# Gate weights and gate groups moved forward, identity transposes ahead of x, last block in halves

## The diff under test

It does five things. The weights wg are requested right behind wv, and the loads of chunks 4 to 7 wait for the first half of wg in place of the second half of wv. The four gate groups of superblock 0 are computed before the transposes of chunk 4 and the q groups of superblock 1, and ScalarE's, VectorE's and GpSimd's programs and the banks follow that order; chunk 8 is normalised by the path of the first eight. TensorE transposes the identity 112, 16 and 8 times ahead of and between its first pieces of work. Chunk 1 is normalised in two halves by ScalarE and VectorE. The last block of the second stage is computed in two halves of 256 columns, each with its own counts, tanh, products, residual sum (on VectorE) and store.

```diff
+    NX0 = min(9, NCH)
+    NL, HW = NB - 1, FH // 2
-    GORDER = ([(0, kind, i) for kind in "qkv" for i in range(4)]
-              + [(0, "g", 0), (0, "g", 1)] + [(1, "q", i) for i in range(4)]
-              + [(0, "g", 2), (0, "g", 3)]
+    GORDER = ([(0, kind, i) for kind in KINDS for i in range(4)]
+              + [(1, "q", i) for i in range(4)]
...
-    GBANK0 = (0, 1, 2, 4, 5, 6, 7, 0, 1, 2, 4, 5, 6, 4, 0, 1, 2, 7, 5, 6)
+    GBANK0 = (0, 1, 2, 4, 5, 6, 7, 0, 1, 2, 4, 5, 6, 4, 5, 6, 0, 1, 2, 7)
...
-        return (a_xn0, c + 1) if c < 8 else (g_xn, c - 7)
+        return (a_xn0, c + 1) if c < NX0 else (g_xn, c - NX0 + 1)
...
# TensorE
+        def pjl(h):
+            if h == 0:
+                e.wait_ge(v_ac, 5 * (NL - 3) + 5)
+            for ft in range(NFT):
+                m = e.matmul(lbank(h)[:, 0:HW], HF[:, ft * SW + 3 * CH:ft * SW + 4 * CH],
+                             pj[:, ft * D + FH + h * HW:ft * D + FH + (h + 1) * HW],
+                             start=ft == 0, stop=ft == NFT - 1)
+            m.then_inc(p_pl, 1)
+        def keep_busy(n):
+            for _ in range(n):
+                e.transpose(bank[6].bitcast(BF16)[:, 0:P], identb, identb)
         e.wait_ge(d_cb, 16)
+        keep_busy(112)
         xt(0)
+        keep_busy(16)
         e.wait_ge(v_xr, 1)
+        e.wait_ge(v_xn1, 1)
         xt(1)
+        keep_busy(8)
...
             vgroup(0, i)
+        for i in range(4):
+            if i % 2 == 0:
+                e.wait_ge(d_wt["wg"][i // 2], 16)
+            bank_free(gnum(0, "g", i))
+            qkg(0, "g", i)
         xt(4)
...
             qkg(1, "q", j, 0, 2 * CH)
-        e.wait_ge(d_wt["wg"][0], 16)
-        for i in range(2):
-            bank_free(gnum(0, "g", i))
-            qkg(0, "g", i)
         xt(6)
...
             qkg(1, "q", j, 2 * CH, SW)
-        e.wait_ge(d_wt["wg"][1], 16)
-        for i in range(2, 4):
-            bank_free(gnum(0, "g", i))
-            qkg(0, "g", i)
...
-                for n in range(8 * s, min(8 * s + 8, NB - 2)):
+                for n in range(8 * s, min(8 * s + 8, NL)):
                     wom(n)
                     pjs(n)
-        for n in (NB - 2, NB - 1):
-            pjs(n)
-        for n in (NB - 2, NB - 1):
-            wom(n)
+        for h in range(2):
+            pjl(h)
+        wom(NL)
# ScalarE
+            hi = FH if c == 1 else D      # in xnorm0: the columns of XN that it writes
...
         vcopy(0, 1)
-        xnorm0(4)
         vcopy(0, 2)
...
         vcopy(0, 3)
-        for c in range(5, 8):
-            xnorm0(c)
         gate(0, 0)
+        xnorm0(4)
         gate(0, 1)
-        if NCH > 8:
-            lnsum(8)
-            lnsq(8)
-        for i in range(4):
-            phi(1, "q", i)
+        xnorm0(5)
         gate(0, 2)
+        xnorm0(6)
         gate(0, 3)
+        xnorm0(7)
+        phi(1, "q", 0)
+        phi(1, "q", 1)
+        if NX0 > 8:
+            xnorm0(8)
+        phi(1, "q", 2)
+        phi(1, "q", 3)
# VectorE
         xrcopy(0)
+        e.tensor_scalar(out=XN[1][:, FH:D], in0=XB[1][:, FH:D], scalar1=STATS[1][:, 4:5],
+                        scalar2=STATS[1][:, 5:6], op0=ALU.mult, op1=ALU.add
+                        )._wait_ge(g_nm, 2).then_inc(v_xn1, 1)
         bn(2)
...
-        bn(4)
-        bn(5)
-        bn(6)
-        xrcopy(4)
-        xrcopy(5)
-        bn(7)
         e.wait_ge(a_tb, 21)
         e.tensor_tensor(out=tiles(DMASK, H), in0=tiles(DMASK, H),
                         in1=zmask.unsqueeze(1).to_broadcast([P, H, P]), op=ALU.mult
                         ).then_inc(v_su, 1)
-        xrcopy(6)
-        xrcopy(7)
+        for c in range(4, 8):
+            bn(c)
+        for c in range(4, 8):
+            xrcopy(c)
+        if NX0 > 8:
+            bn(8)
         for i in range(4):
             phi(1, "q", i)
...
+        for h in range(2):
+            # five counts of 256 columns, then behind both halves:
+            # TG/AC product, product with bank[6 + NL % 2], residual sum, for each half
...
# GpSimd's program
-        for i in range(2):
-            wload(wv, wv_d, i * 2048, (i + 1) * 2048, d_wt["wv"][i])
-        scale_bias(4)
-        scale_bias(5)
-        for i in range(2):
-            wload(wg, wg_d, i * 2048, (i + 1) * 2048, d_wt["wg"][i])
-        scale_bias(6)
-        scale_bias(7)
+        for name, buf, src in (("wv", wv, wv_d), ("wg", wg, wg_d)):
+            for i in range(2):
+                wload(buf, src, i * 2048, (i + 1) * 2048, d_wt[name][i])
+        for c in range(4, NX0):
+            scale_bias(c)
# SyncE
-        e.wait_ge(d_wt["wv"][1], 16)
+        e.wait_ge(d_wt["wg"][0], 16)
         for c in range(4, 8):
             xload(c)
-        e.wait_ge(d_wt["wg"][1], 16)
```

More of the change, by code:

```diff
@@ L157, in build_program @@
         sem("p_" + n) for n in ("xt", "kt", "sc", "ca", "g", "o", "st", "yt", "lg")]
-    v_bn, v_xr, v_k2, v_at, v_qf, v_kf, v_dn, v_rc, v_yn, v_sb, v_yb, v_su, v_nl = [
+    v_bn, v_xn1, v_xr, v_k2, v_at, v_qf, v_kf, v_dn, v_rc, v_yn, v_sb, v_yb, v_su, v_nl = [
         sem("v_" + n) for n in
-        ("bn", "xr", "k2", "at", "qf", "kf", "dn", "rc", "yn", "sb", "yb", "su", "nl")]
+        ("bn", "xn1", "xr", "k2", "at", "qf", "kf", "dn", "rc", "yn", "sb", "yb", "su", "nl")]
     a_xn0, a_sum, a_sq, a_rl, a_ex, a_v, a_th, a_su, a_tb = [
@@ L169, in build_program, with lbank, lhalf @@
     g_ot = sem("g_ot")
+    p_pl, v_cl, a_tl, v_gl, v_ol, d_ol = [
+        sem(n) for n in ("p_pl", "v_cl", "a_tl", "v_gl", "v_ol", "d_ol")]
+    NL, HW = NB - 1, FH // 2
+    def lbank(h):
+        return bank[(3 + NL % 3, 0)[h]]
+    def lhalf(ap, h):
+        return ap[:, h * HW:(h + 1) * HW]
     def tok(b, c, n):
@@ L518, in xnorm0 @@
             st = STATS[c % 4]
-            e.activation(XN[c % 2][:], XB[c % 4][:], AF.Identity, scale=st[:, 4:5],
+            hi = FH if c == 1 else D
+            e.activation(XN[c % 2][:, 0:hi], XB[c % 4][:, 0:hi], AF.Identity, scale=st[:, 4:5],
                          bias=st[:, 5:6])._wait_ge(g_nm, c + 1).then_inc(a_xn0, 1)
@@ L528, in lnsq @@
         def lnsq(c):
-            e.wait_ge(a_sum, c - 7)
-            e.wait_ge(g_mean, c - 7)
+            e.wait_ge(a_sum, c - NX0 + 1)
+            e.wait_ge(g_mean, c - NX0 + 1)
             st = STATS[c % 4]
@@ L644, in act_program @@
                 tanh(n)
-        tanh(NB - 1)
+        e.wait_ge(v_gg, NL - 1)
+        for h in range(2):
+            e.activation(lhalf(TG[NL % 2], h), lhalf(AC[NL % 2], h), AF.Tanh, scale=0.1
+                         )._wait_ge(v_cl, 5 * h + 5).then_inc(a_tl, 1)
     def dve_program(e):
@@ L852, in dve_program @@
                 gg(n)
[L853 to L863, removed]
+                ot(n)
+        e.wait_ge(d_out[NL % 3], 16 * (NL // 3))
+        e.wait_ge(d_xo[NL % 3], 16 * (NL // 3 + 1))
+        for h in range(2):
+            y, ac = lbank(h)[:, 0:HW], lhalf(AC[NL % 2], h)
+            e.tensor_scalar(out=ac, in0=y, scalar1=THS[0], scalar2=1.0, op0=ALU.is_gt,
+                            op1=ALU.mult)._wait_ge(p_pl, h + 1).then_inc(v_cl, 1)
+            for k in range(1, 5):
+                e.scalar_tensor_tensor(out=ac, in0=y, scalar=THS[k], in1=ac, op0=ALU.is_gt,
+                                       op1=ALU.add)._wait_ge(v_cl, 5 * h + k).then_inc(v_cl, 1)
+        e.wait_ge(p_wo, NB)
+        for h in range(2):
+            ac, gh, oh = [lhalf(b, h) for b in (AC[NL % 2], GG[NL % 2], OT[NL % 3])]
+            e.scalar_tensor_tensor(out=gh, in0=lhalf(TG[NL % 2], h), scalar=1.0, in1=ac,
+                                   op0=ALU.add, op1=ALU.mult
+                                   )._wait_ge(a_tl, h + 1).then_inc(v_gl, 1)
+            e.scalar_tensor_tensor(out=oh, in0=lhalf(bank[6 + NL % 2], h), scalar=0.1, in1=gh,
+                                   op0=ALU.mult, op1=ALU.mult
+                                   )._wait_ge(v_gl, h + 1).then_inc(v_ol, 1)
+            e.tensor_tensor(out=oh, in0=oh, in1=lhalf(XO[NL % 3], h), op=ALU.add
+                            )._wait_ge(v_ol, h + 1).then_inc(v_end, 1)
     def pool_program(e):
@@ L880, in stats_mean @@
             e.tensor_scalar(out=st[:, 1:2], in0=st[:, 0:1], scalar1=-1.0 / D, scalar2=0.0,
-                            op0=ALU.mult, op1=ALU.add)._wait_ge(a_sum, c - 7
+                            op0=ALU.mult, op1=ALU.add)._wait_ge(a_sum, c - NX0 + 1
                                                                 ).then_inc(g_mean, 1)
@@ L886, in xnorm @@
             e.tensor_scalar(out=st[:, 3:4], in0=st[:, 2:3], scalar1=1.0 / D, scalar2=EPS_LN,
-                            op0=ALU.mult, op1=ALU.add)._wait_ge(a_sq, c - 7
+                            op0=ALU.mult, op1=ALU.add)._wait_ge(a_sq, c - NX0 + 1
                                                                 ).then_inc(g_var, 1)
             e.tensor_tensor(out=st[:, 4:5], in0=st[:, 3:4], in1=MHALF[:], op=ALU.pow
-                            )._wait_ge(g_var, c - 7).then_inc(g_rstd, 1)
```

(28 more changed lines are left out.)

## The program it belongs to

```python
xn = layernorm(x)                                     # x: 8 x 4096 x 1024
# recurrent layer, H = 8 heads of DK = 64
q, k = elu(xn @ W_Q.T) + 1, elu(xn @ W_K.T) + 1
v, gate = xn @ W_V.T, sigmoid(xn @ W_g_w.T + W_g_b)
S = gamma * S + k_t v_t^T;  z = gamma * z + k_t       # over the tokens, for each head
out_t = (S q_t) / (z q_t + 1e-6)
s = (out * gate) @ W_O.T
# feed-forward layer with five threshold steps
h = square(relu(xn @ W_fc.T));  y = h @ W_proj.T
g = silu(number_of_spikes_in_5_steps(y) / 5)
return x + s * g
```

## Baseline

| | before |
|---|---|
| median of 3 runs | 1264.46 us (1264.17 to 1478.07) |
| profiled execution, its own time | 1265.25 us |
| its span, slowest core (core 4) | 1263.7 us (cores 1258.1 to 1263.7) |
| TensorE busy | 1221.7 us, 97% |
| VectorE / ScalarE / GpSimd busy | 55% / 30% / 17% |
| chain of work that ended last | TensorE 93%, DMA 2%, VectorE 2%, issue 1%, ScalarE 1% |
| TensorE's granted clock, 40 to 50 us and 50 to 60 us | 0.70 and 0.79 |

### Its profile

The page is one execution under the profiler, slowest core; times in us unless marked ns, Lnnn a source line. Parts: engine busy times, 40 slices in busy tenths (PEclk is TensorE's granted clock), DMA queues, the critical chain, the costliest instruction groups (busy, mean ns, idle before and its releaser), DMA issues.

```text
span 1263.7 us, 18381 instructions; the slowest of 8 cores (1258.1 to 1263.7 us)
## 1 busy us (share of the span) xinstructions
PE 1221.7 (97%) x6722; PEld 590.0 (47%) x6850; DVE 700.3 (55%) x1098; ACT 379.4 (30%) x642; POOL 220.6 (17%) x296
## 2 busy tenths in 40 slices
PE   5699999999999999999999999999999999999997
PEld 3355555555544444444444444444444444444443
DVE  4367777776736544654465355536544653565366
ACT  4666667654220131023103301320131023003200
POOL 2254554532201100110010011001100110110011
PEclk9899999999999999999999999999999999999999
DMA  9667767421881201210121012002201220211011
GB/s 164 199 155 179 166 165 177 125 80 29 139 175 51 84 17 43 74 52 17 67 68 50 24 61 84 17 34 67 67 17 50 68 66 1 67 67 50 1 51 58
DMA packets 40890, 98.86 MB, mean 78 GB/s; under 512 B 4321, under 2 KB 12642, under 8 KB 38754
## 3 DMA queue, kind: packets, MB, share of 16 engines
q1 hardware_dynamic: 34320, 75.64, 17.7%
q0 software_dynamic: 6336, 22.02, 11.3%
q10 hardware_dynamic: 146, 0.00, 0.0%
HBM read 90.31 MB, written 29.36 MB: 95 GB/s over the span
## 4 chain that ended last, share of the span: by engine, by line
PE 93%; DMA 2%; DVE 2%; issue 1%; ACT 1%; POOL 0%; SPq 0%; DVEq 0%; ACTq 0%
PE pb L352 35%; PE pb L333 35%; PE pb L250 11%; PE pb L371 4%; PE pb L263 4%; DMA wv_sb<-wv 1%; PE pb L237 1%; DMA XB<-x_tok 1%; DVE AT L683 1%; PE pb L299 1%; PE pb L310 1%; PE pb L278 1%; PE pb L270 1%; PE pb L317 1%; DVE K L678 0%
## 5 line engine op out<-in xcount | busy, mean ns | idle before, releaser
L352 PE MATMUL pb<-pj_sb,HF 128*128 128x512 bf16 x2007 | 449.3, 379 | 2.2
L333 PE MATMUL pb<-XRF,fc_sb 128*128 128x512 bf16 x1756 | 385.9, 379 | 1.9
L352 PEld LDWEIGHTS pb<-pj_sb,HF 128*128 128x128 bf16 x2048 | 200.4, 98 | 241.6
L727 DVE TENSOR_TENSOR HF<-RL,pb 128x512 bf16<-128x512 bf16 x256 | 175.8, 687 | 232.2 <-ACT RL L570 232.2
L333 PEld LDWEIGHTS pb<-XRF,fc_sb 128*128 128x128 bf16 x1792 | 175.3, 98 | 211.4
L570 ACT ACTIVATE RL<-pb 128x512 bf16<-128x512 f32 x256 | 153.1, 598 | 322.2 <-PE pb L333 313.3
L986 POOL TENSOR_TENSOR OT<-OT,XO 128x512 f32<-128x512 f32 x63 | 79.7, 1265 | 806.6 <-DVE OT L757 806.6
L742 DVE SCALAR_TENSOR_TENSOR AC<-pb,AC 128x512 bf16<-128x512 f32 x256 | 176.7, 690 | 7.8
L575 ACT ACTIVATE TG<-AC 128x512 bf16<-128x512 bf16 x64 | 40.3, 629 | 432.7 <-DVE AC L742 432.7
L738 DVE TENSOR_SCALAR AC<-pb 128x512 bf16<-128x512 f32 x64 | 44.2, 691 | 157.4 <-PE pb L352 157.4
L749 DVE SCALAR_TENSOR_TENSOR GG<-TG,AC 128x512 bf16<-128x512 bf16 x64 | 45.3, 708 | 39.1 <-ACT TG L575 39.0
(11 more groups left out here) (88 smaller groups left out, 868.8 us busy)
## 6 DMA issues: line engine op xcount, KB each, us to landing
XB<-x_tok SPq DMA_DIRECT2D x32, 512.0 KB, 7.3
XO<-x_tok SPq DMA_DIRECT2D x64, 256.0 KB, 3.0
out<-OT SPq DMA_DIRECT2D x64, 256.0 KB, 2.3
fc_sb<-fc POOLq DMA_DIRECT2D x16, 512.0 KB, 7.5
pj_sb<-pj POOLq DMA_DIRECT2D x16, 512.0 KB, 12.4
XRF<-xr_s SPq DMA_DIRECT2D x7, 1024.0 KB, 4.8
xr_s<-XRB SPq DMA_DIRECT2D x4, 1024.0 KB, 6.8
xr_s<-XRA SPq DMA_DIRECT2D x4, 1024.0 KB, 6.8
```

The lines of the kernel that those rows point to most:

```text
L333: m = e.matmul(fbank(f), fc[:, (ft * 8 + dk) * P:(ft * 8 + dk + 1) * P], xr[:, dk * SW:(dk + 1) * SW], start=dk == 0, stop=dk == 7)
L352: m = e.matmul(bank[3 + n % 3], HF[:, ft * SW + t * CH:ft * SW + (t + 1) * CH], pj[:, ft * D + d * FH:ft * D + (d + 1) * FH], start=ft == ...
L727: e.tensor_tensor(out=HF[:, ft * SW:(ft + 1) * SW], in0=RL[f % 2][:], in1=fbank(f), op=ALU.mult)._wait_ge(a_rf, f + 1).then_inc(v_h, 1)
```

## Timing with the edit

The kernel needs nearly the same time, 0.28% less.

| | before | after |
|---|---|---|
| median, undisturbed executions | 1264.3 us | 1260.9 us (1259.21 to 1261.41) |
| ratio, 95% interval | | 0.9972 (0.9961 to 0.9982) |
| profiled execution / its slowest span | 1265.25 / 1263.7 us | 1260.68 / 1259.1 us (core 0) |

The kernel is faster by 3.4 us, 0.28%; 9 us were predicted, and the time lies above the range.

A forecast was written before the change was run, and what follows sets the result against it. TensorE, 97% busy, was taken to bound the kernel, so only the first 70 us and the tail could win. Sum: 1264.5 - 7.5 (gap) - 0.3 (start) - 1.2 (tail) = 1255.5 us, range 1251.5 to 1260 us.

The forecast's parts named there:

- the gap: Between the v groups of superblock 0 and the loop over superblocks: 28.0 us long, predicted to shrink by 7.5 us.
- the start: First matmuls: identity transposes and the split of chunk 1 speed them up, but they then wait for wv; 0.3 us.
- the tail: Behind the last projection, 7.67 us: in halves, part starts before the projection ends and the first store is hidden; 1.2 us.
- wait for q's feature map: At the first carried product in the loop: the feature map, no longer hidden by gate groups, delays it 1 to 2 us.
- the mechanism in the gap: Behind v: gate groups fill the gap, wg complete by 42 us; their 7 us hide x4, about 3 us later.
- at most 10 to 11 us can go: Between v and the loop: ceiling on the saving, from 28.0 us holding 16.5 to 18.5 us of work.
- The way to the other side: Behind v: wg and x contend, late x4 moves the gap behind the gate groups, feature map adds; about 1265 us, chance unstated.

## Review

### Why the prediction was too optimistic

The prediction took 9 us off 1264.5 us: 7.5 us in the gap between the v groups of superblock 0 and the loop, 0.3 us at the start, 1.2 us in the tail. Measured were 3.4 us. The gap, from the end of the v groups to the loop, shrank by 5.0 us in the median of the cores, but the first iteration of the loop grew by 3.8 us, so 1.2 us were left of the 7.5 us. The main cause is that most of the gap's gain was given back twice: as a wait for q's feature map in the first iteration, and as a TensorE clock that falls in and behind the waits that remain. With the v group put ahead of that wait the kernel took 1258.8 us in place of 1260.9 us, and with TensorE's four waits for VectorE's copies of the transposed chunks 4 to 7 filled besides with transposes of the identity, so that the clock stays up, 1257.0 us. These two account for 3.9 of the 5.4 us between 1260.9 us and the forecast of 1255.5 us.

- **Right: the mechanism in the gap.** With wg requested right behind wv, the gate groups follow v without a pause on every core, and the waits of 2.96 and 3.42 us for normalised x are gone. The work itself was sized well too: on the slowest core the gap is 22.2 us, of which 4.4 us are waits (1.54 + 0.98 + 0.98 + 0.88) and 1.7 us a slow half of q (5.31 less 3.65), which leaves 16.1 us of work, where 16.5 to 18.5 us were estimated.
- **Wrong: "at most 10 to 11 us can go", less some, is 7.5 us.** The prediction took 16.5 to 18.5 us of work from a gap of 28.0 us (which leaves 9.5 to 11.5 us) and set some returns against the rest. The step that failed is what was set against that ceiling: it allowed about 3 us in all. TensorE waits for the copy of each of the chunks 4 to 7 before it goes on, 0.9 to 1.5 us each time, 4.4 us in the sum on the slowest core; the trace of the kernel before already showed waits of 1.03 and 0.88 us of this kind. That VectorE copies chunk 4 only behind the statistics of chunk 7 was foreseen, and lengthens only the first of these waits, 1.54 us where the next took 0.98 us. And both halves of q were counted at 3.65 us; on five of eight cores the first still took 5.1 to 5.3 us. So the gap shrank by 5.0 us in the median of the cores, not by the 9 us or so that 7.5 us and a later wait of 1 to 2 us make. The 28.0 us of the core that was read were besides on the long side: the cores' median was 27.1 us.
- **Mis-sized: the wait for q's feature map, "1 to 2 us".** The prediction let this wait hold up the first carried product by 1 to 2 us. The wait was seen, and measured 2.05 us; its second price was not. Behind it the clock was at its lower level on six of eight cores: the v group took 2.7 to 3.2 us in place of 1.9 us, and the first iteration 11.0 us in place of 7.2 us, 3.8 us more. With the same wait filled with identity transposes it took 9.4 us, so 1.6 us of the 3.8 us are the clock and 2.2 us the wait. Part of the wait is the normalisation of chunk 8, 1.23 us on ScalarE between the second and third feature map; taking it out of there alone was not tried.
- **Right: the start is worth next to nothing.** Predicted 0.3 us; without the 136 identity transposes the kernel took 1260.7 us, the same as with them. The reason given, that the groups then wait for wv, is right in part: three cores waited for wv, 0.2 to 1.1 us, but five waited for wq, 0.7 to 1.7 us, which was not named, and the transposes let the work on chunk 0 start 0.6 us later in the median. The split of chunk 1 was not tried alone.
- **Right: the tail.** Predicted 1.2 us; with the last block whole the kernel took 1262.1 us, 1.2 us more. By the traces, from the second iteration's k group to the end, the halves are worth 1.7 us.
- **The way to the other side** was a late chunk 4 that only moves the gap, with the uncovered feature map on top. The first half did not come: on no core of the kernel after did TensorE wait for normalised x behind the gate groups (with two copy waits filled, one core waited 1.0 us for it). The second half did, with the 3.8 us of the first iteration.
- **Still open: 1.5 us.** Even the kernel at 1257.0 us does not reach 1255.5 us. Its four copy waits still take their time, filled or not, and its first iteration still takes 8.7 us against 7.2 us, with waits of 0.21, 0.19 and 0.42 us in it. That these are the 1.5 us is not shown: no run makes the copies come earlier.

### What to carry to other kernels

When work is moved forward to fill a gap, ask what it was covering where it stood: here the gate groups hid ScalarE's feature map, and that wait opened at once. Price a wait on TensorE twice, by its length and by what the matmuls behind it cost at the lower clock, and count the short waits that the rows already show, since they remain. Where a wait can't go, put useful work into it first (2.1 us here); transposes of the identity into a spare bank buy back only the clock.

### What the runs showed of the hardware

- **A row of short waits can cost the clock.** In the kernel after no wait of TensorE between v and the loop was longer than 2.6 us and most were 0.9 to 1.5 us, yet five of eight cores fell to the lower level in the first half of q (granted clock 0.72 from 51 to 57 us on core 0). Filling the first two waits with transposes of the identity did not keep it up on five cores: their second half of q, behind the two open waits, took 5.32 us. Only with all four filled did all cores stay at 1.00. What decides between the cores that fall and those that don't is not shown.
- **The same wait costs some cores and not others.** Behind 2.04 to 2.05 us of waiting the v group took 1.9 us on two cores of the kernel after and 2.7 to 3.2 us on six; it was slow on seven of eight cores with the last block whole, and on seven of eight without the transposes at the start (2.5 to 3.6 us). The spread of the cores' spans (1253.1 to 1259.1 us) goes in part with it: the fastest core is the only one that was slow neither there nor in q, but it was also the first to end v (38.3 us, where the slowest core took 41.0 us).
- **Transposes raise the clock as matmuls do.** In the kernel after, core 0, the 112 transposes of the identity begin at 3.50 us, 21 of them fall into the 2 us from 4 us on and 40 into the 2 us from 8 us on, and the first 16 q matmuls then take 1.91 us, against 3.25 to 3.57 us without them (the pace shows it; the clock column reads 1.00 from the start). With identity transposes in all four copy waits and the v group ahead, the granted clock also stayed at 1.00 from 51 to 63 us. The Trainium skill, "TensorE: Matmul & The Clock Gate", Part 4 (PE-mode transpose), says that the full clock doesn't engage for transposes since they don't count as activity in the same way; the measurement decides, and it says otherwise here. The numbers agree with the Trainium skill, "TensorE: Matmul & The Clock Gate", Part 1 (The HAM clock gate), by which the lower level is the default and activity lifts it.
